# Memory units of the second layer as high and low rows, with two fp32r passes for their output product

## What was changed

`readT` now holds its 64 columns twice, so the same six matmuls give the memory units in rows 0 to 63 and again in rows 64 to 127. Gelu writes all 128 rows in fp32 into `mem32`; ScalarE then copies them into `mem` as fp32r (high parts), and VectorE overwrites rows 64 to 127 with the fp32 value minus the high part. The output product becomes two fp32r matmuls, `mem` with `back_lo` and with `back_hi`, each with `W2` transposed twice, one copy above the other. For that `W2` is loaded twice, by two DMAs, and its preparation is a wide job. The zero fill of `readT` and the ones and zeros of `mem` are gone. `b2` is loaded as a tile of 128 equal rows, and VectorE adds it to `x1` once a batch (128x1024), ahead of the final addition.

```diff
         (("up_hi", [P, KC, HC, P], F32R), ("up_lo", [P, KC, HC, P], F32R),
          ("downT_hi", [P, HC, C], F32R), ("downT_lo", [P, HC, C], F32R),
          ("readT_hi", [P, KC, P], F32R), ("readT_lo", [P, KC, P], F32R),
+         ("back_hi", [P, C], F32R), ("back_lo", [P, C], F32R),
          ("sp", [P, HC, P], F32), ("spread", [P, HC, P], F32R), ("shutT", [P, 2, T], F32R),
          ("m1T", [P, KC, M1], F32), ("rT", [P, KC, NB], F32), ("number", [P, NB], F32)))
     tokens, early = share(
...
     sb = g["sb_in"](ctx)
     return dict(
         rb=sb("rb", [P, NB]),
-        backT=sb("backT", [P, C]),
+        b2=sb("b2", [P, C]),
         b1=sb("b1", [P, HC]),
         l1_load=ctx.enter_context(nc.semaphore("l1_load")))
 
...
                 ("probT0", [P, off[NT]], F32), ("probT1", [P, off[NT]], F32), ("v", [P, 2, NT, P], F32),
                 ("yT_hi", [P, HP, T], F32R), ("yT_lo", [P, HP, T], F32R),
                 ("area_w1", [P, KC * F], F32), ("area_w2", [P, GRP * NF * C], F32)),
-            (("mem", [P, T], F32), ("hT_hi", [P, HC, T], F32R), ("hT_lo", [P, HC, T], F32R), ("hT", [P, HC, T], F32)),
+            (("mem32", [P, T], F32), ("mem", [P, T], F32R), ("hT_hi", [P, HC, T], F32R), ("hT_lo", [P, HC, T], F32R), ("hT", [P, HC, T], F32)),
             (("below", [P, 6 * off[NT] + 2 * NT * P + 2 * HP * T - HP * C], F32), ("proj_in", [P, HP, C], F32)))
         prob = [[scores[f"prob{u}{h}"] for h in range(2)] for u in range(2)]
         probT = [scores[f"probT{h}"] for h in range(2)]
...
         w1n = [g["w1n0"], g["w1n1"]]
         w2n = area_w1[:, :].rearrange("p (k f) -> p k f", k=KC)
         wk = area_w2[:, 0:KC * C].rearrange("p (k c) -> p k c", k=KC)
-        m2n = area_w2[:, KC * C:KC * C + KC * M1].rearrange("p (k m) -> p k m", k=KC)
-        at = KC * (C + M1)
+        m2n = area_w2[:, KC * C:KC * (C + 2 * M1)].rearrange("p (k m) -> p k m", k=KC)
+        at = KC * (C + 2 * M1)
         m1n, rn = area_w2[0:M1, at:at + C], area_w2[0:NB, at + C:at + 2 * C]
 
         jobs = []
...
             jobs.append(((downT_hi[:, h:h + 2, :], downT_lo[:, h:h + 2, :]), P,
                          [w2n[:, k, (h + i) * P:(h + i + 1) * P] for i in range(2) for k in range(KC)]))
         jobs += [((rT[:, :, :],), NB, [rn[:, k * P:(k + 1) * P] for k in range(KC)]),
-                 ((backT[0:M1, :],), P, [m2n[:, k, :] for k in range(KC)]),
+                 ((l2["back_hi"][:, :], l2["back_lo"][:, :]), P, [m2n[:, k, :] for k in range(KC)]),
                  ((m1T[:, :, :],), M1, [m1n[:, k * P:(k + 1) * P] for k in range(KC)]),
-                 ((readT_hi[:, :, 0:M1], readT_lo[:, :, 0:M1]), M1, None)]
+                 (tuple(r[:, :, :].rearrange("p k (i m) -> p k i m", i=2) for r in (readT_hi, readT_lo)), M1, None)]
         wide = [n for n in range(len(jobs)) if len(jobs[n][0]) == 2]
 
         def filled(n):
             dst, width, srcs = jobs[n]
             rows, cols = dst[0].shape[0], width * len(srcs or (0,) * KC)
             view = bQ[n % 2][0:rows, 0:cols]
+            if srcs is None:
+                return view.rearrange("p (k m) -> p k m", k=KC).unsqueeze(2).to_broadcast([P, KC, 2, M1])
             return view.rearrange("p (a b) -> p a b", b=dst[0].shape[2]) if len(dst[0].shape) == 3 else view
         jobs_at = {(NTURN - 2 + n // 4, n % 4): (n,) for n in range(8)}
         jobs_at.update({(NTURN, 0): (8, 9), (NTURN, 1): (10, 11)})
 
         second = second_layer(nc, t, out, dict(
-            g, ctx=ctx, up_hi=up_hi, up_lo=up_lo, downT_hi=downT_hi, downT_lo=downT_lo, readT_hi=readT_hi, readT_lo=readT_lo,
+            g, ctx=ctx, back_hi=l2["back_hi"], back_lo=l2["back_lo"], up_hi=up_hi, up_lo=up_lo, downT_hi=downT_hi, downT_lo=downT_lo, readT_hi=readT_hi, readT_lo=readT_lo,
             spread=spread, shutT=shutT, rT=rT, number=number, area_raw=area_raw, area_sq=area_sq, hidden=hidden,
             hT=hidden["hT"], area_w1=area_w1, area_w2=area_w2, bF=bS[1:3], bR=bS[0], bU=bQ, bD=bR[0:2], bMem=bR[2],
             x1_stored=xr_store, prepared=prepared))
...
                 load_w2(0)
                 eng.dma_start(proj_in[:, :, :], t["L0_attn_Wproj"].rearrange("(h p) c -> p h c", p=P)).then_inc(wp_load.sem, 16)
                 eng.dma_start(g["rb"][:], t["L1_ffn_router_b"].partition_broadcast(P)).then_inc(g["l1_load"], 16)
-                eng.dma_start(g["backT"][g["M1"]:g["M1"] + 1, :], t["L1_ffn_b2"].unsqueeze(0)).then_inc(g["l1_load"], 16)
+                eng.dma_start(g["b2"][:, :], t["L1_ffn_b2"].partition_broadcast(P)).then_inc(g["l1_load"], 16)
                 with nc.allow_non_contiguous_dma(reason="1024 biases, once"):
                     eng.dma_start(g["b1"][:, :], t["L1_ffn_b1"].rearrange("(h p) -> p h", p=P)).then_inc(g["l1_load"], 16)
 
...
                     if s == NTURN - 1:
                         eng.wait_ge(pe_eo.sem, pe_eo.at(E - 1))
                         for dst, src in ((rn, t["L1_ffn_router_w"]), (m1n, t["L1_attn_W1"]),
-                                         (m2n[:, :, :], t["L1_attn_W2"].rearrange("(k p) m -> p k m", p=P)),
+                                         (m2n[:, :, 0:M1], t["L1_attn_W2"].rearrange("(k p) m -> p k m", p=P)),
+                                         (m2n[:, :, M1:2 * M1], t["L1_attn_W2"].rearrange("(k p) m -> p k m", p=P)),
                                          (wk[:, :, :], t["L1_attn_W_K"].rearrange("(k p) c -> p k c", p=P))):
                             eng.dma_start(dst, src).then_inc(small_load.sem, 16)
                     if s > 0 and s % HP == 0:
...
                             eng.tensor_copy(dst[0], filled(n)).then_inc(prep_done.sem, 1)
                     if (s, slot) == (NTURN, 1):
                         eng.wait_ge(prep_done.sem, prep_done.at(len(jobs) - 1))
-                        for part in (readT_hi, readT_lo):
-                            eng.tensor_scalar(part[:, :, M1:P], up_lo[:, :, 0, M1:P].bitcast(F32), 0.0, None, ALU.mult)
                         eng.wait_ge(spread_set.sem, spread_set.at(0))
                         eng.tensor_copy(spread[:, :, :], sp[:, :, :]).then_inc(prepared.sem, 1)
 
...
         def memory(b):
             eng.wait_ge(lo_done.sem, lo_done.at(b))
             eng.wait_ge(shutT_done.sem, shutT_done.at(b))
-            eng.wait_ge(mem_done.sem, mem_done.at(b - 1))
+            eng.wait_ge(mem32_done.sem, mem32_done.at(b - 1))
             product(b, bMem, readT_hi, readT_lo, True, pe_mem)
 
         def up(b, hs):
...
         def down(b, ns):
             for n in ns:
                 if n == 0:
-                    eng.wait_ge(mem_one.sem, mem_one.at(0))
                     eng.wait_ge(mem_done.sem, mem_done.at(b))
                 if n % 2 == 0:
                     eng.wait_ge(out_done.sem, out_done.at(b - 1, n // 2 + 1))
                 o = bD[n // 2][:, (n % 2) * C:(n % 2 + 1) * C]
-                eng.matmul(o, mem[:, n * P:(n + 1) * P], backT[:, :], start=True, stop=False)
+                for w in (back_lo, back_hi):
+                    eng.matmul(o, mem[:, n * P:(n + 1) * P], w[:, :], start=(w is back_lo), stop=False)
                 for h in range(HC):
                     if n == 0:
                         eng.wait_ge(relu_done.sem, relu_done.at(b, h + 1))
...
         def memory(b):
             eng.wait_ge(pe_mem.sem, pe_mem.at(b))
             eng.wait_ge(pe_down.sem, pe_down.at(b - 1))
-            eng.activation(mem[0:M1, :], bMem[0:M1, :], ACT.Gelu).then_inc(mem_done.sem, mem_done.unit)
+            eng.activation(mem32[:, :], bMem[:, :], ACT.Gelu).then_inc(mem32_done.sem, mem32_done.unit)
+
+        def memory_high(b):
+            eng.wait_ge(mem32_done.sem, mem32_done.at(b))
+            eng.activation(mem[:, :], mem32[:, :], ACT.Copy).then_inc(mem_hi_done.sem, mem_hi_done.unit)
 
         def relu(b, hs):
             for h in hs:
...
         def turn(b):
             memory(b)
             relu(b, range(0, 3))
+            memory_high(b)
             copy_x(b + 1)
             relu(b, range(3, HC))
 
         def last(b):
             memory(b)
-            relu(b, range(HC))
+            relu(b, range(0, 3))
+            memory_high(b)
+            relu(b, range(3, HC))
         copy_x(0)
         for b in range(B - 1):
             turn(b)
         last(B - 1)
 
     def gpsimd(eng):
-        eng.memset(mem[M1:P, :], 0.0).then_inc(mem_one.sem, mem_one.unit)
-        eng.wait_ge(mem_one.sem, mem_one.at(0, 1))
-        eng.memset(mem[M1:M1 + 1, :], 1.0).then_inc(mem_one.sem, mem_one.unit)
-        eng.wait_ge(mem_one.sem, mem_one.at(0))
         for b in range(0, B):
             eng.wait_ge(var_done.sem, var_done.at(b))
             eng.wait_ge(xn_done.sem, xn_done.at(b - 1))
...
                 eng.tensor_tensor(hT_lo[:, h, :], hT[:, h, :], hT_hi[:, h, :].bitcast(F32),
                                                     ALU.subtract).then_inc(relu_lo_done.sem, relu_lo_done.unit)
 
+        def memory_low(b):
```

(29 more changed lines are left out.)

## What the kernel has to compute

```python
def _gelu_exact(x): return 0.5 * x * (1.0 + erf(x * INV_SQRT2))
# memory read: 64 units per token
K = einsum('bth,kh->btk', x, W_K)
reads = einsum('btd,hd->bth', _gelu_exact(einsum('btk,dk->btd', K, W1)), W2)   # W1 (64, 256), W2 (256, 64)
# feed-forward: 16 blocks of 64 hidden units, the best 4 of each token kept
prob = softmax(xf @ router_w.T + router_b); _, idx = top_k(prob, 4)
mask = zeros((n, 16), bool).at[arange(n)[:, None], idx].set(True)
h = relu(where(mask[:, :, None], einsum('nd,ibd->nib', xf, w1b) + b1b, 0.0))
y = einsum('nib,dib->nd', h, w2b) + b2
# the block
xn = layernorm(x)
x = x + reads(xn) + y(xn)
```

## The kernel as it stood

| | before |
|---|---|
| median of 3 runs | 1371.68 us |
| lowest and highest | 1370.08, 1376.79 us |
| profiled execution: time, span | 1374.09 us, 1372.4 us |
| mean granted TensorE clock in it | 0.983 |
| PE busy | 1321.2 us (96%) |
| DVE busy | 1057.4 us (77%) |
| ACT busy | 938.2 us (68%) |
| chain that ended last: PE, ACT, DVE | 76%, 13%, 4% |

### Its profile

How to read it: one execution, slowest core, us unless ns; L and a number is a source line. 1 busy time by engine, 2 the same in 40 slices (tenths; PEclk the granted TensorE clock), 3 DMA queues, 4 the chain that set the end, 5 groups by cost and what they waited for, 6 DMA issues and landing times.

```text
span 1372.4 us, 31987 instructions
## 1 busy us (share of the span) xinstructions
PE 1321.2 (96%) x11472; PEld 1114.1 (81%) x11472; DVE 1057.4 (77%) x3292; ACT 938.2 (68%) x2357; POOL 194.8 (14%) x564
## 2 busy tenths in 40 slices
PE   4989999999999999999999999999999799999998
PEld 2678888888888888888888888878887588999897
DVE  6869996999699699969996996999699665544542
ACT  5759885888588588858886895988588433333333
POOL 4612111111011111111110111111111100000000
PEclk8699999999999999999999999999999899999999
DMA  5552241323233232413232332223132221111100
GB/s 209 189 167 87 73 136 54 119 101 100 73 102 107 75 98 74 134 57 117 101 106 67 106 103 83 91 83 126 65 109 67 79 70 43 43 43 43 43 16 31
DMA packets 88335, 123.15 MB, mean 90 GB/s; under 512 B 8577, under 2 KB 74482, under 8 KB 88178
## 3 DMA queue, kind: packets, MB, share of 16 engines
q1 hardware_dynamic: 87858, 121.11, 27.6%
q10 hardware_dynamic: 320, 0.00, 0.0%
HBM read 101.69 MB, written 19.40 MB: 88 GB/s over the span
## 4 chain that ended last, share of the span: by engine, by line
PE 76%; ACT 13%; DVE 4%; issue 2%; DMA 0%; POOL 0%; SPq 0%; ACTq 0%; DVEq 0%; POOLq 0%
PE at L848 15%; PE at L861 9%; PE at L900 8%; PE at L928 8%; PE at L1581 7%; PE at L972 7%; PE at L1617 7%; ACT prob L1114 5%; PE at L881 2%; PE at L939 2%; PE at L892 2%; ACT probT L1123 1%; PE at L886 1%; ACT area_raw L1071 1%; ACT L1133 1%
## 5 line engine op out<-in xcount | busy, mean ns | idle before, releaser
L1114 ACT ACTIVATE prob<-prob,low 128x512 f32<-128x512 f32 (+3 forms) x512 | 280.8, 551 | 115.9 <-DVE low L1268 115.9
L1268 DVE CUSTOM_DVE_ANT_0 prob<-at,mask 128x512 f32<-128x512 f32 (+3 forms) x512 | 219.8, 485 | 9.8 <-PE at L861 9.8
L848 PE MATMUL at<-w_hi,c_lo 128*128 128x386 f32 x512 | 189.9, 371 | 1.5 <-DVE area_raw L1213 1.5
L848 PE MATMUL at<-w_lo,c_hi 128*128 128x386 f32 x512 | 174.0, 340 | 0.0
L848 PE MATMUL at<-w_hi,c_hi 128*128 128x386 f32 x512 | 173.8, 340 | 0.0
L1281 DVE TENSOR_SCALAR prob<-prob,rec 128x512 f32<-128x512 f32 (+3 forms) x512 | 169.4, 395 | 4.5
L900 PE MATMUL at<-ident,prob 128*128 128x128 f32 x1280 | 165.6, 276 | 3.1 <-DVE low L1268 1.8
L928 PE MATMUL at<-probT,v 128*32 128x512 f32 (+3 forms) x2048 | 152.9, 439 | 4.6 <-DVE probT L1291 2.8
L900 PEld LDWEIGHTS at<-ident,prob 128*128 128x128 f32 x1280 | 143.5, 142 | 10.6 <-DVE yT_lo L1297 1.6
L928 PEld LDWEIGHTS at<-probT,v 128*32 128x32 f32 x2048 | 68.2, 110 | 90.5 <-issue 81.8
L1123 ACT ACTIVATE probT<-at 128x512 f32<-128x512 f32 (+1 forms) x256 | 130.3, 536 | 5.3 <-PE at L900 2.7
(11 more groups left out here) (225 smaller groups left out, 3243.5 us busy)
## 6 DMA issues: line engine op xcount, KB each, us to landing
area_w<-in_L_ffn_w SPq DMA_DIRECT2D x65, 1024.0 KB, 5.7
bias<-in_L_ffn_w SPq DMA_DIRECT2D x160, 32.0 KB, 4.5
x_in<-in_L_attn_x SPq DMA_DIRECT2D x8, 512.0 KB, 5.5
xr<-in_L_attn_x SPq DMA_DIRECT2D x8, 512.0 KB, 4.9
eo_d<-hidT SPq DMA_DIRECT2D x32, 128.0 KB, 1.8
x_d<-xr SPq DMA_DIRECT2D x8, 512.0 KB, 3.0
area_raw<-x_d SPq DMA_DIRECT2D x8, 512.0 KB, 3.9
out<-area_raw SPq DMA_DIRECT2D x8, 512.0 KB, 2.9
```

The source lines that it names most:

```text
L848: m = eng.matmul(bQ[n % 2][:, 0:W], a[:, (j // HP) % 2, k, n * P:(n + 1) * P], w[:, k, j % HP, :], start=start, stop=(k == KC - 1 and a is ...
L1114: eng.activation(sl, sl, ACT.Exp, scale=-1.0, bias=low[:, i:i + 1], accum_out=den[:, i:i + 1]).then_inc(exp_done.sem, 1)
L1268: eng.tensor_tensor_reduce(out=prob[s % 2][h][:, off[c]:off[c + 1]], in0=bC[i][:, at:at + (c + 1) * P], in1=mask[:, (NT - 1 - c) * P:T], s ...
```

## Expected

The prediction took TensorE to set the second layer's pace. Its terms, -6.2 (product) + 2.4 (copy) + 0.8 (preparation) = -3.0 us, gave 1368.7 us, range 1365.0 to 1372.5 us.

## Measured

The edit hardly moved the run time (-0.29%).

| | before | after |
|---|---|---|
| median | 1371.96 us (18 runs) | 1367.36 us (18 runs) |
| lowest and highest | 1369.82, 1377.61 us | 1365.86, 1373.55 us |
| profiled execution: time, span | 1374.09, 1372.4 us | 1366.04, 1364.3 us |
| PE busy | 1321.2 us | 1308.9 us |
| DVE busy | 1057.4 us | 1072.9 us |

The ratio after to before is 0.9971, with a 95% interval of 0.9959 to 0.9983: faster by 4.0 us (2.3 to 5.6 us), within 0.5%. The interval is wide because 6 of the 18 executions before and 5 of the 18 after took about 5 us longer than the others; after, those 5 had a mean granted clock of 0.980 to 0.982 and the others 0.984 to 0.989. The predicted 1368.7 us is 1.3 us above the measured median, and the range of 1365.0 to 1372.5 us holds it.

The account below looks back on a forecast made before the run.

Parts of the forecast that it names:

- The product's price: Second layer's 32 output groups: two fp32r matmuls (0.24 us) replace one fp32 (0.43 us), saving 0.19 us each, 6.2 us.
- The copy's price: ScalarE's added memory-tile copy, about 0.55 us, delays the fourth relu pair about 0.3 us a batch, 2.4 us in eight.
- The step that failed: ScalarE has only 0.24 us idle before the fourth relu pair, so the copy delays TensorE's weight load by 0.55 - 0.24.
- The preparation: Before the second layer: one more small load, and a ScalarE copy then VectorE subtraction for back weights; estimated 0.8 us added.
- The bias addition and the subtraction on VectorE: Second layer: subtraction falls into VectorE's gaps; addition, about 1.3 us, falls into its 5.26 us output wait and costs nothing.
- ScalarE's load: Second layer, from about 1117 us: VectorE and ScalarE are about half busy while TensorE sets the pace.
- The strongest way to end slower: Late relu pair ripples through later ones, 1.1 us a batch, 8.8 us in all; preparation loses 2 us; 1376 us.

## Looking back

### Why the prediction was right, and which terms were off

**The main cause.** The kernel got 4.0 us faster (interval 2.3 to 5.6 us) because each of the 32 output groups of the second layer begins with two fp32r matmuls instead of one fp32 matmul, while TensorE sets the pace. With the fp32 matmul put back into the kernel after (which leaves out the low part of the back weights) and all else kept, a batch takes 32.36 instead of 31.52 us (0.83 us more before rounding, 6.7 us in eight), and the kernel is at 1.0016 of before (0.9997 to 1.0036): no gain is left. In the chain of waits the product went from 0.43 to 0.23 us.

The Trainium skill, "FP8 and Floating Point Precision", TensorE Precision Notes, says that true fp32 takes four passes through the array. The traces agree roughly: 0.43 us for the fp32 matmul is 3.7 times the 0.117 us step of one fp32r matmul of the same size.

**Where a batch's time goes.** The rows of the chain that ended last, summed over one batch of the second layer (mean of five, in us). "Sets of six" are the 128x512 matmuls of the hidden groups and of the memory units. A "mask matmul" (`spread` with `shutT`) opens each hidden group; TensorE's waits for ScalarE's relu pairs show in it. The last column is the measured period.

| kernel | products | 24 matmuls behind them, four times | sets of six, nine | mask matmuls, eight | rest | batch |
|---|---|---|---|---|---|---|
| before | 1.72 | 11.34 | 12.39 | 2.02 | 4.73 | 32.21 |
| before, all tiles behind the weight area 448 bytes further | 1.72 | 11.24 | 12.59 | 1.95 | 4.73 | 32.22 |
| after | 0.94 | 11.20 | 12.58 | 2.09 | 4.73 | 31.52 |
| after, fp32 product put back | 1.72 | 11.24 | 12.58 | 2.10 | 4.73 | 32.36 |
| after, ScalarE's copy left out | 0.93 | 11.20 | 12.57 | 1.96 | 4.73 | 31.37 |
| after, those tiles where they were before | 0.96 | 11.35 | 12.38 | 2.19 | 4.73 | 31.61 |

**The product's price, forecast as 0.19 us a group and 6.2 us in all, was right.** The products' own rows differ by 0.78 us a batch with the tiles of after (6.2 us in eight) and by 0.76 us with the tiles of before. Putting the fp32 product back cost 6.7 us because the 24 matmuls behind it and a wait grew by 0.05 us a batch as well, which the forecast did not name.

**The copy's price, forecast as 0.3 us a batch and 2.4 us in all, was mis-sized by a factor of two.** The mechanism was right: ScalarE's copy delays the fourth relu pair, and TensorE waits for that pair (0.20 us of wait became 0.30). With the copy left out a batch gets 0.15 us shorter, 1.2 us in all. The table gives the same price without that run: with and without the copy the mask matmuls differ by 0.15 us where both kernels have the fp32 product and the shifted tiles, and by 0.17 us where both have the tiles of before.

The step that failed took the 0.24 us of idle time shown ahead of the relu pair for all of ScalarE's slack. Instructions of ScalarE that follow each other overlap: in the kernel before, the two halves of a relu pair start 0.59 us apart (1158.07 and 1158.66 us) and last 0.69 us. The slack is to be read from starts: the two input copies began 1.33 us ahead of the relu pair before (1156.74 and 1158.07 us) and 0.96 us after (1154.18 and 1155.14 us), when nothing idle stood between them, so there was 0.37 us of slack. The copy itself moved what followed by 0.52 us (1153.66 to 1154.18 us), and 0.52 - 0.37 = 0.15 us is what was measured. The Trainium skill, "ScalarE: Activation LUTs", What ACT_TABLE_LOAD costs, gives an overlap of about 93 ns for back-to-back ACTIVATEs; the 0.69 - 0.59 = 0.10 us here agrees.

**The preparation, forecast as 0.8 us, cost somewhat more.** From the issue of the first small load to the start of the transposes of the last attention turn it took 8.7 and 8.3 us in the two traces with the old preparation, and 9.4 to 10.0 us in the four with the new one: about 1.25 us more on the means. Two parts can be named: one more DMA issue, 0.51 us, and the ScalarE copy with the wait around it, which put 0.85 us instead of 0.37 us between TensorE's transposes and VectorE's next copy. The other 0.25 us lie in the landing of the last load (2.77 and 2.94 us against 2.68 to 3.12 us) and in TensorE's transposes behind it (0.65 and 0.87 us against 0.85 to 1.02 us), which vary from run to run. No run put the old preparation into the kernel after, so this price rests on the comparison of traces.

**The bias addition and the subtraction on VectorE were forecast to cost nothing.** The trace of the kernel after agrees: the addition takes 1.20 us and 3.53 us of waiting for TensorE remain behind it. They were not taken out alone, but the table leaves little room for a cost: its rest column is the same in all kernels, with them and without.

**ScalarE's load.** The forecast called VectorE and ScalarE about half busy in the second layer. By the stretch of four batches before, VectorE was busy 51% of the time and ScalarE 36%. No term of the sum used it.

**The sum.** By the traces: -6.7 for the product, +1.2 for the copy, +1.25 for the preparation, about -4.3 us, against a forecast of -3.0 and a measured -4.0 us. The copy came out 1.2 us cheaper than forecast, the put-back product 0.5 us dearer and the preparation 0.45 us dearer. So it was partly luck that the sum missed by no more than the copy's term alone: the preparation's error offset part of the others. The strongest way to end slower, a late relu pair that ripples through the later groups for 1.1 us a batch, did not come about: the relu pair behind the late one again had idle time ahead of it (0.22 us). With the tiles in their old places it had none, but the pair after it had 0.57 us, so the delay ended there.

What stays open is why the place of a tile changes a matmul's pace, and whether the start of the kernel gained anything. Over the first 100 us the granted clock was 0.83 in both traces of kernels with the old code and 0.88 to 0.90 in the four with the new, and an attention output projection at about 340 us began 1.0 to 1.6 us earlier in those four. But the mean granted clock over whole executions covers nearly the same span in both, 0.981 to 0.991 in 25 executions of before and 0.980 to 0.993 in 42 executions with the new code, and the terms above add up to the measured time without such a gain.

### What to carry to other kernels

Where TensorE sets the pace, a small fp32 matmul is worth splitting: stacking high and low rows of a 64-row operand into the rows that otherwise hold zeros makes two fp32r passes of what was 0.43 us of fp32, for 0.23 us. Price work added to a nearly full engine by distances between starts, not by its duration less the idle time shown, since neighbours overlap. And when a term of the sum is a few tenths of a microsecond in a loop, compare the loop's period, which repeats within hundredths of a microsecond, and not whole times, which a run's granted clock moves by microseconds.

### What the runs showed of the hardware that was not expected

The pace of a matmul depends on where its tiles lie in SBUF. With only an unused pad added to the kernel before, which moves all tiles behind the weight area by 448 bytes on each partition, the sets of six 128x512 fp32r matmuls went from between 1.36 and 1.40 us to between 1.39 and 1.41 us (12.39 to 12.59 us in the nine of a batch, 1.6%) and those of 24 of 128x256 from 2.83 or 2.84 us to between 2.80 and 2.83 us in the five batches compared (11.34 to 11.24 us in the four of a batch, 0.9%); putting the tiles back in the kernel after reversed both. Together with shorter waits for ScalarE they cancel here, 32.21 and 32.22 us a batch, but a kernel with only one of the two kinds would show it as a change of its own.

The length of a stretch at the half clock differs between executions. Behind the wait for the small loads, the same 32 matmuls of the last attention turn took 4.16 us in the profiled execution of before, 2.71 us in that of before with the pad, 2.36 us in that of after and 3.98 us in that of after without the copy; over 1085 to 1098 us the granted clock was 0.61, 0.74, 0.74 and 0.61 in the same order, between full speed (2.4 GHz) and its half (1.2 GHz). In all of them it was 1.00 over 1060 to 1085 us and 0.50 over 1089 to 1092 us. The fall follows the stretch in which TensorE waits for these loads, and its length does not go with the kernel.
